# Second GCN edge stage: scaling of the nodes' own rows moved to ScalarE, their addition to TensorE

## The chip, the cores and the metric

The kernel runs on one core of a Trainium2 chip. The metric is device time in microseconds from the first to the last instruction of one execution of the whole program. Five engines work side by side, each with a queue of its own in program order: TensorE (matmuls into PSUM), VectorE and ScalarE (elementwise work), GpSimd (here gathers and scatters by index) and SyncE (SP, which issues the plain DMA transfers). They wait for one another through semaphores.

## The reference

A graph network in four parts over 50,000 nodes of 128 features and 25,000 edges (`src`, `dst`, sorted by `dst`), everything in float32: two GCN convolutions, two SAGE convolutions, three layers with edge attributes, four attention layers, with layernorm, relu and a residual between the parts. The part that matters here is the GCN with the residual and layernorm that follow it:

```python
def gcn_conv(x, W, b, src, dst, n_nodes):      # src, dst with a self-loop for each node
    xw = x @ W
    deg = segment_sum(ones, dst)
    dis = where(deg > 0, rsqrt(maximum(deg, 1e-12)), 0.0)
    msgs = (dis[src] * dis[dst])[:, None] * xw[src]
    return segment_sum(msgs, dst) + b

h = maximum(layernorm(x), 0)
x = x + gcn_conv(relu(gcn_conv(h, W1, b1)), W2, b2)
h = maximum(layernorm(x), 0)                   # goes on to the SAGE part
```

For a node with incoming edges the second convolution is thus the weighted sum over its edges, plus its own row times `dis * dis` (the self-loop, "own row" below), plus `b2`.

## The kernel before

The nodes with incoming edges take a path of their own: the edges lie in `T` = 196 tiles of 128, four tiles make a quad, and there are 49 quads, worked from the last to the first. Such nodes go through twelve stages in order (`KINDS`): a first one (X), C1 and C2 (the two GCN convolutions), S1 and S2 (SAGE), LA, LA, LB (edge attributes), GA three times and GZ (attention). A stage begins when the rows of the stage before are stored in DRAM, because it gathers from them (`stage_stored`, the gathers in line 1013).

In C2 a quad `n` goes through the engines like this (`h` is `n` modulo 2, for everything that has two buffers):

- GpSimd gathers the four tiles of source rows into `G`, which has room for all tiles of the stage, so that gathers run ahead of the sums.
- SP loads the quad's own rows into `OWNS[h]` (line 809) and its residual rows into the single buffer `XIN` (815), stores the new residual from `RB` (821) and the normalized rows from `GN` (830), quad after quad in this order.
- VectorE builds the selection matrices `LO`, `FS` and `S` two quads ahead in four pieces, s3 (lines 1393, 1400 and 1411), s2, s1, s0 (line 1411 each).
- TensorE (`tile`, `carries`): for each quad a matmul that puts the bias b2 into the sums' bank of PSUM, three matmuls with `FS` for sums that start in an earlier tile, four with `S`, then four with `LO` that add sums carried over from other tiles, from `CR`. In float32 each matmul but the bias is two instructions.
- ScalarE copies the first sums (65 rows) into `CR` ahead of the carries, and one row of the finished sums behind them (`carried`); in between it forms the square root of the variance (`sqrts`), and after that normalizes: four operations GN <- RB with relu, a scale and a bias per row (`scaled`).
- VectorE (`finish`): multiplies the own rows by `dis2` (L1514), waits for the sums, adds both into `U` (L1517), builds s3, adds the residual into `RB` (L1521), builds s2, takes the statistics of `RB` (1434, 1437) with s1 and s0 between, and forms `rs` and `nb` (1444, 1445) once ScalarE has the root. `step` issues an operation, then the work given as "meanwhile", and then waits for the operation's own end.

`RB`, `GN` and `XIN` are single buffers. Before L1521 of the next quad VectorE waits for the residual load, for the store of RB of the quad before, and for its four normalizations:

```python
dve.wait_ge(xin.sem, xin.at(s, n, "rows"))
dve.wait_ge(st_x.sem, st_x.at(s, n))
dve.wait_ge(ad.sem, ad.last(s, n, "g"))
```

ScalarE in C2 takes, for quad `n`: first sums of `n + 1`, root of `n`, last row of `n + 1`, normalization of `n`. TensorE takes the tiles and carries of `n + 1` in the turn of `n`. Stage C1, which works on turned sums, already has its own rows scaled on ScalarE and added by TensorE with the identity (`scale_own`, `sums_turned`).

Of the kernel before, what the change touches and what calls it, by code (L numbers as in the profile page):

```python
# [24 lines left out]
D = 128  # L25
# [74 lines left out]
def gnn_program(nc, a, out):  # L100
    f32, i32, bf16 = mybir.dt.float32, mybir.dt.int32, mybir.dt.bfloat16
    ALU, ACT, AX = mybir.AluOpType, mybir.ActivationFunctionType, mybir.AxisListType
    ds = bass.ds
    ctx = ExitStack()
    with ctx:
# [143 lines left out]
        OWNS = (OWN, F4)  # L249
# [77 lines left out]
        def steps(name, order, by=1, start=0):  # L327
# [6 lines left out]
        carry = steps("carry", {k: ("firsts", "t0") for k in AGG if k not in TURNED})  # L334
        summed = steps("summed", {k: four for k in TURNED})
        placed = steps("placed", {k: ("rows",) for k in TURNED})
        scaled_own = steps("scaled_own", {"C1": ("own",)})
        own_turned = steps("own_turned", {"S1": ("oT",)})
        own_kept = steps("own_kept", {"S1": ("oT",)})
        mprod = steps("mprod", {"LA": four, "LB": four, "GA": ("quad",), "GZ": four}, 1, 4)  # L340
# [7 lines left out]
        vd = steps("vd", {  # L348
            "X": ("stats", "aggr", "rs", "nb"),
            "C1": ("h1b",),  # L350
            "C2": ("own", "comb", "x", "stats", "aggr", "rs", "nb"),
            "S1": ("rB",),
            "S2": ("comb", "x", "stats", "aggr", "rs", "nb"),
            "LA": ("stats", "aggr", "rs", "nb"),
# [296 lines left out]
        def _(sp):  # L651
# [135 lines left out]
            for s, kind in STAGES[1:]:  # L787
# [14 lines left out]
                    sp.dma_start(eat[:, :], EAT[:, ds(quad(n) * QR, QR)]).then_inc(eas.sem, 16)  # L802

                def load_own(n, h):
                    used, step = {"S1": (own_turned, "oT"), "C1": (agg, "t0")}.get(kind, (vd, "comb"))
                    first = isinstance(n, int) and n < 2
                    sp.wait_ge(used.sem, used.at(s, 0) if first else used.at(s, n - 2, step))
                    w = GW if kind in ATTENDED else D
                    sp.dma_start(OWNS[h][:, :, 0:w], quad_rows(OWN_SRC[s], quad(n))).then_inc(own[h].sem, 16)
# [262 lines left out]
        def _(dve):  # L1072
# [431 lines left out]
            def finish(s, kind, n, h, ahead, turn=0):  # L1504
# [5 lines left out]
                else:  # L1510
                    A, U4, own4 = all_sums(h), by_bank(U[:, :, :]), by_bank(OWNS[h][:, :, 0:D])
                if kind == "C2":
                    dve.wait_ge(own[h].sem, own[h].at(s, turn, "rows"))
                    ins = v.tensor_tensor(own4, own4, wide(dis2[:, ds(Q4, 4)], D), ALU.mult)  # L1514
                    step(s, n, ins, "own")
                    aggregated(s, n)
                    step(s, n, v.tensor_tensor(U4, A, own4, ALU.add), "comb", s3)  # L1517
                    dve.wait_ge(xin.sem, xin.at(s, n, "rows"))
                    dve.wait_ge(st_x.sem, st_x.at(s, n))
                    dve.wait_ge(ad.sem, ad.last(s, n, "g"))  # L1520
                    step(s, n, v.tensor_tensor(RB[:, :, :], U[:, :, :], XIN[:, :, :], ALU.add), "x", s2)  # L1521
                    sums(s, n, RB, "", (s1,), (s0,))
                    coef(s, n)
                elif kind == "S2":
# [175 lines left out]
        def _(pe):  # L1700
# [137 lines left out]
            def tile(s, n, h, j, between=None):  # L1838

                kind = KINDS[s]  # L1840
                w = GW if kind in ATTENDED else D
                if j == 3:
                    if kind == "GA":
                        pe.wait_ge(mprod.sem, mprod.at(s, n, "quad"))
                    if kind == "GZ":
                        pe.wait_ge(mprod.sem, mprod.at(s, n, "t0"))

                    if kind in ("LA", "LB"):
                        pe.wait_ge(ad.sem, ad.at(s, n, "n") - 2 * len(ad.order[kind]))
                        mm(PS[:, 2 * h, :], ones_bias[:, :], eb2[:, s - 5, :, :].rearrange("p j c -> p (j c)"),  # L1850
                           True, False)
                    else:
                        pe.wait_ge(vd.sem, vd.at(s, n, "comb") - 2 * len(vd.order[kind]))
                        if kind == "C2":
                            mm(PS[:, 2 * h, :], ones_bias[:, :], eb2[:, 4, :, :].rearrange("p j c -> p (j c)"),
                               True, False)

                def rows_of(i):
                    if kind in ("LA", "LB"):
                        pe.wait_ge(mprod.sem, mprod.at(s, n, f"t{i}"))  # L1860
                    elif kind not in ATTENDED:
                        pe.wait_ge(gat[i].sem, gat[i].at(s, n, "rows"))
                    return G[:, ds(n * (-4) + (4 * LAST + i), 1), 0:w].rearrange("p t c -> p (t c)")

                pe.wait_ge(sel.sem, sel.at(s, n, f"t{j}"))
                if j == 3:
                    for i in (3, 2, 1):
                        at = FIRSTS * (i - 1)
                        r = mm(first_sums(kind, w), FS[:, h, at:at + FIRSTS], rows_of(i), i == 3, i == 1)
                    r.then_inc(rsum.sem, 1)  # L1870
                opens = kind not in ("C2", "LA", "LB") and (j == 3 or (j == 2 and kind not in ONE_BANK))
                mm(sums_of(kind, h, j, w), S[:, 4 * h + j, :], rows_of(j), opens, False)
                if between:
                    between()

            def carries(s, n, h):

                kind = KINDS[s]
                w = GW if kind in ATTENDED else D
                high = CARRY_ROW[4] + 1  # L1880
                pe.wait_ge(carry.sem, carry.at(s, n, "firsts"))
                for i in (3, 2, 1, 0):
                    closes = i == 0 or (i == 1 and kind not in ONE_BANK)
                    r = mm(sums_of(kind, h, i, w), LO[0:high, 4 * h + i, :], CR[0:high, h, 0:w], False, closes)
                r.then_inc(agg.sem, 1)
# [211 lines left out]
        def _(act):  # L2097
# [147 lines left out]
                        act.wait_ge(agg.sem, agg.at(s, n, "t0"))  # L2245
                        f(CR[row:row + 1, 1 - h, 0:w], sums_of(kind, h, j, w, 1), ACT.Copy).then_inc(carry.sem, 1)

            def finish(s, kind, n, h, ahead):

                late = not isinstance(n, int) or n > 0  # L2250

                if kind == "C2":
# [2 lines left out]
                    ahead(0)  # L2255
                    act.wait_ge(st_t.sem, st_t.at(s, n))
                    scaled(s, n, ACT.Relu)
                elif kind == "S2":
                    at = n if isinstance(n, int) else 2
                    ahead(3)  # L2260
# [60 lines left out]
            def turned_stage(s, kind):  # L2321
# [3 lines left out]
                    act.wait_ge(pd.sem, pd.at(s, n, "rA" if kind == "S1" else "rows"))  # L2325
                    f(RO[:, :, 0:D], bank(7), ACT.Copy).then_inc(ad.sem, 1)

                def scale_own(n, h, m):
                    Q4 = n * (-4) + 4 * LAST
                    act.wait_ge(own[h].sem, own[h].at(s, m, "rows"))  # L2330
                    for j in range(4):
                        row = OWNS[h][:, j, 0:D]
                        i = f(row, row, ACT.Copy, scale=dis2[:, ds(Q4 + j, 1)])
                    i.then_inc(scaled_own.sem, 1)

                def body_c1(n, h, m):
                    if among(n, -1):
                        out_rows(n - 1)
                    if among(n):
                        act.wait_ge(pd.sem, pd.at(s, n, "h1a"))  # L2340
                        f(H1T[:, 0, :], PS[:, 5, :], ACT.Relu, bias=b1[:, 0:1]).then_inc(ad.sem, 1)
                    if among(n, 3):
                        scale_own(n + 3, 1 - h, m + 1 + h)

                def body_s1(n, h, m):
                    if among(n):
# [46 lines left out]
            for s, kind in STAGES:  # L2393
# [7 lines left out]
                    turned_stage(s, kind)  # L2401
                    continue

                def quad(n, h, s=s, kind=kind):
                    at = n if isinstance(n, int) else 1
                    edge = kind in ("LA", "LB")

# [4 lines left out]
                            if j == 3 and edge and at < LAST - 1:  # L2412
                                edge_relu(s, n + 2)

                    finish(s, kind, n, h, next_tiles)
                    if kind == "LA" and at == LAST:
                        tail_out(s, n)
                    if kind == "GA" and at == LAST:
# [5 lines left out]
                if kind == "GZ":  # L2424
                    act.wait_ge(m_v.sem, m_v.at(0, ATTENTION.index(s), "weights"))
                    weighted(s, 0, 3, 2, 1, 0)
                    weighted(s, 1, 3, 2, 1, 0)
                carried(s, 0, 0, 3, 2, 1, 0)
                quad(0, 0)
                quad(1, 1)  # L2430
                quad(2, 0)
                with act.Fori(1, LAST // 2 - 1) as m:
                    quad(m * 2 + 1, 1)
                    quad(m * 2 + 2, 0)
                quad(LAST - 1, 1)
                quad(LAST, 0)

# [24 lines left out]
```

## Time and the profile before

| | |
|---|---|
| median of 3 runs | 6044.38 us (6036.24 to 6045.49) |
| profiled execution, its own time | 6039.01 us |
| its span in the trace | 6037.3 us |
| busy: TensorE, VectorE, GpSimd, ScalarE | 71%, 64%, 60%, 44% of the span |
| mean granted clock of TensorE | 0.878 |
| stage C2, first gather to the next stage's first gather | 1888.32 to 2189.40 us |

Times in the trace count from the start of the span. A row of the timeline has start, duration, engine, line, operation, output <- inputs, the number of instructions in the row, and in brackets the idle time of the engine before it with what ended that. PE is TensorE's matmul, DVE VectorE, ACT ScalarE, POOL GpSimd, SPq an issue by SyncE. Matmuls are recorded at line 1706 and ScalarE's operations at 2099, both helpers, so tiles tell them apart. A row by stretch has the stretch and its length, then the busy time (and number of instructions) of PE, PEld (weight loads), DVE, ACT and POOL, the granted clock, the mean busy share of the DMA engines, and GB/s.

### The profile page before, as it was taken

Reading aid. Unit: us, or ns where it says so; the run is one execution under the profiler, and the core shown is the slowest. Engines: PE = TensorE matmul, PEld = TensorE weight load, DVE = VectorE, ACT = ScalarE, POOL = GpSimd, SP = SyncE. Lnnn points to the kernel's source line nnn. Section 1 sums busy time; section 2 is a strip of 40 time slices with the busy share of each in tenths; the row PEclk is TensorE's granted clock in tenths of the full one; section 3 lists DMA queues with packets and bytes.
Section 4 is the critical chain, followed back from the end, with each engine's and each line's share of the span. In section 5 each row is a group of like instructions: output and inputs, shape, how many; then the busy total and the mean of one; then the engine's idle time right before and its main releaser. Section 6 shows DMA issues by size and latency. Waiting matters only on the chain. (4 is left out here: it accounts for less than half of the span.)

```text
span 6037.3 us, 124057 instructions
## 1 busy us (share of the span) xinstructions
PE 4279.2 (71%) x28221; PEld 3601.8 (60%) x28462; DVE 3841.6 (64%) x13671; ACT 2662.5 (44%) x6722; POOL 3601.5 (60%) x4389
## 2 busy tenths in 40 slices
PE   3777777777798679778989777667865865840365
PEld 2555555555586567667888666556765864840254
DVE  5666666666666876676666677328635933975465
ACT  2555555555443433456666566323332332320243
POOL 3444444444476757675756670575575666667687
PEclk9888888988898889999999888889998998975666
DMA  2444444444455867784433453783594486469332
GB/s 81 145 151 149 153 154 154 154 150 149 130 149 164 228 187 206 202 233 122 115 100 115 121 147 100 214 253 87 148 289 122 113 248 204 107 224 389 95 104 81
DMA packets 1087163, 971.96 MB, mean 161 GB/s; under 512 B 113212, under 2 KB 845969, under 8 KB 1087031
## 3 DMA queue, kind: packets, MB, share of 16 engines
q1 hardware_dynamic: 992950, 805.93, 43.0%
q0 software_dynamic: 94080, 164.48, 10.7%
q8 instruction: 57, 0.93, 0.1%
q14 instruction: 76, 0.61, 0.0%
HBM read 489.22 MB, written 484.70 MB: 161 GB/s over the span
## 5 line engine op out<-in xcount | busy, mean ns | idle before, releaser
L1013 POOL DMA_INDIRECT G<-table,idx_all x1568 | 1545.3, 986 | 855.0 <-issue 482.1
L1013 POOL DMA_INDIRECT G<-table,idx_l x588 | 592.1, 1007 | 310.2 <-issue 178.2
L1706 PE MATMUL PS<-G,S 128*128 (+2 forms) x3528 | 659.1, 298 | 14.7 <-DVE S L1411 6.9
L1706 PE MATMUL PS<-CR,LO 97*128 97x128 f32 (+1 forms) x3528 | 526.8, 297 | 143.5 <-ACT CR L2099 143.2
L963 POOL DMA_INDIRECT XIN<-in_x,idx_x x196 | 188.9, 964 | 689.0 <-ACT GN L2099 542.2
L1706 PEld LDWEIGHTS PS<-CR,LO 97*128 97x128 f32 x3528 | 477.6, 209 | 168.8 <-ACT CR L2099 168.5
L1706 PEld LDWEIGHTS PS<-G,S 128*128 128x128 f32 x3528 | 561.0, 212 | 25.7 <-DVE S L1411 11.7
L2099 ACT ACTIVATE CR<-PS 65x128 f32<-65x128 f32 (+1 forms) x882 | 236.4, 268 | 718.8 <-PE PS L1706 714.4
L1706 PE MATMUL PS<-G,FS 128*65 (+2 forms) x2646 | 419.4, 298 | 185.0 <-DVE den L1549 127.1
L1703 PE MATMUL PS<-ident,G 128*128 128x128 f32 x1372 | 244.0, 290 | 357.8 <-ACT G L2099 329.3
L1706 PE MATMUL PS<-WX,OT 128*128 128x132 f32 (+1 forms) x2744 | 471.0, 293 | 13.5 <-ACT OT L2099 12.9
L1706 PEld LDWEIGHTS PS<-G,FS 128*65 128x65 f32 x2646 | 329.3, 150 | 248.0 <-issue 214.3
L1703 PEld LDWEIGHTS PS<-ident,G 128*128 128x128 f32 x1372 | 162.1, 147 | 476.0 <-issue 423.3
L1706 PEld LDWEIGHTS PS<-WX,OT 128*128 128x128 f32 x2744 | 396.8, 205 | 25.0 <-ACT OT L2099 20.9
L2099 ACT ACTIVATE G<-G 128x128 f32<-128x128 f32 x784 | 323.1, 482 | 165.9 <-DVE G L1238 105.6
L1706 PE MATMUL PS<-UT,w 128*128 128x512 f32 x492 | 376.2, 909 | 15.5 <-ACT UT L2099 14.5
L2099 ACT ACTIVATE RO<-PS 128x512 f32<-128x512 f32 (+1 forms) x441 | 264.4, 600 | 168.8 <-PE PS L1706 133.7
L1706 PE MATMUL PS<-w,H1T 128*128 128x128 f32 x2352 | 292.1, 278 | 54.5 <-DVE H1T L1273 52.5
L1393 DVE TENSOR_TENSOR LO<-iota_row,relK 128x512 f32<-128x512 f32 x441 | 329.4, 747 | 0.0
L1217 DVE BATCH_NORM_STATS2 G<-G 128x6 f32<-128x128 f32 x1176 | 251.8, 276 | 106.4 <-DMA G<-in_x 106.4
L1409 DVE TENSOR_SCALAR S<-iota_row,rel 128x128 f32<-128x128 f32 x980 | 319.4, 338 | 0.0
L1706 PEld LDWEIGHTS PS<-w,H1T 128*128 128x128 f32 x2352 | 275.7, 193 | 68.1 <-issue 68.0
(339 smaller groups left out, 10486.2 us busy)
## 6 DMA issues: line engine op xcount, KB each, us to landing
table<-G SPq DMA_DIRECT2D x392, 256.0 KB, 2.7
table<-RO SPq DMA_DIRECT2D x343, 260.0 KB
table<-RO SPq DMA_DIRECT2D x245, 256.0 KB
XIN<-xrows SPq DMA_DIRECT2D x196, 256.0 KB
F<-table SPq DMA_DIRECT2D x168, 260.0 KB
table<-OWN SPq DMA_DIRECT2D x147, 260.0 KB
xrows<-RB SPq DMA_DIRECT2D x147, 256.0 KB
OWN<-table SPq DMA_DIRECT2D x124, 260.0 KB
```

The lines of the kernel that those rows point to most:

```text
L963: g.indirect_dma_start(M[:, j, :], None, x, bass.IndirectOffsetOnAxis(ap=idx_x[:, t:t + 1], axis=0)).then_inc(gat[j].sem, 16)
L1013: g.indirect_dma_start(G[:, t, 0:w], None, TAB[s], bass.IndirectOffsetOnAxis(ap=idx[:, t:t + 1], axis=0)).then_inc(gat[t % 4].sem, 16)
L1217: i = v.bn_stats(PST[k][:, j, :], PX[k][q[2]][:, j, :])
L1393: v.tensor_tensor(LO[:, 4 * h:4 * h + 4, :], iota_row[:, :].unsqueeze(1).to_broadcast([P, 4, P]), wide(relK[:, ds(Q4, 4)], P), ALU.is_equal)
L1409: i = v.tensor_scalar(to, iota_row[:, :], rel[:, ds(Q4 + j, 1)], None, ALU.is_equal)
L1703: return nc.tensor.transpose(o, i, ident[0:k, 0:k])
L1706: return nc.tensor.matmul(o, l, r, start=start, stop=stop)
L2099: return nc.scalar.activation(o, i, fn, **kw)
```

## The change

In C2 the own rows are multiplied by `dis2` on ScalarE: four operations a quad, two quads ahead, behind the normalization of quad `n`; the first two quads' before the stage's first copy. TensorE adds them to the sums with four matmuls whose stationary operand is the identity, before the carries. VectorE loses L1514 and L1517; L1521 takes the sums from PSUM, and s3 is built behind L1521. TensorE's wait for a free bank and SP's wait before a load of own rows follow the new last readers. `scale_own` moves out of the C1 code with its index as an argument. The diff, cut to its core:

```diff
-        scaled_own = steps("scaled_own", {"C1": ("own",)})
+        scaled_own = steps("scaled_own", {"C1": ("own",), "C2": ("own",)})
...
-            "C2": ("own", "comb", "x", "stats", "aggr", "rs", "nb"),
+            "C2": ("x", "stats", "aggr", "rs", "nb"),
...
                 def load_own(n, h):
-                    used, step = {"S1": (own_turned, "oT"), "C1": (agg, "t0")}.get(kind, (vd, "comb"))
+                    used, step = {"S1": (own_turned, "oT"), "C1": (agg, "t0"), "C2": (agg, "t0")}.get(kind, (vd, "comb"))
...
                 if kind == "C2":
-                    dve.wait_ge(own[h].sem, own[h].at(s, turn, "rows"))
-                    ins = v.tensor_tensor(own4, own4, wide(dis2[:, ds(Q4, 4)], D), ALU.mult)
-                    step(s, n, ins, "own")
                     aggregated(s, n)
-                    step(s, n, v.tensor_tensor(U4, A, own4, ALU.add), "comb", s3)
                     dve.wait_ge(xin.sem, xin.at(s, n, "rows"))
                     dve.wait_ge(st_x.sem, st_x.at(s, n))
                     dve.wait_ge(ad.sem, ad.last(s, n, "g"))
-                    step(s, n, v.tensor_tensor(RB[:, :, :], U[:, :, :], XIN[:, :, :], ALU.add), "x", s2)
+                    step(s, n, v.tensor_tensor(RB[:, :, :], A, XIN[:, :, :], ALU.add), "x", s3, s2)
                     sums(s, n, RB, "", (s1,), (s0,))
                     coef(s, n)
...
-                        pe.wait_ge(vd.sem, vd.at(s, n, "comb") - 2 * len(vd.order[kind]))
+                        used = "x" if kind == "C2" else "comb"
+                        pe.wait_ge(vd.sem, vd.at(s, n, used) - 2 * len(vd.order[kind]))
...
                 high = CARRY_ROW[4] + 1
+                if kind == "C2":
+                    pe.wait_ge(scaled_own.sem, scaled_own.at(s, n, "own"))
+                    for i in (3, 2, 1, 0):
+                        mm(sums_of(kind, h, i, w), ident[:, :], OWNS[h][:, i, 0:D], False, False)
                 pe.wait_ge(carry.sem, carry.at(s, n, "firsts"))
...
+            def scale_own(s, n, h, m):
+                Q4 = n * (-4) + 4 * LAST
+                act.wait_ge(own[h].sem, own[h].at(s, m, "rows"))
+                for j in range(4):
+                    row = OWNS[h][:, j, 0:D]
+                    i = f(row, row, ACT.Copy, scale=dis2[:, ds(Q4 + j, 1)])
+                i.then_inc(scaled_own.sem, 1)
...
                     act.wait_ge(st_t.sem, st_t.at(s, n))
                     scaled(s, n, ACT.Relu)
+                    if not isinstance(n, int) or n < LAST - 1:
+                        scale_own(s, n + 2, h, m + 1)
...
+                if kind == "C2":
+                    scale_own(s, 0, 0, 0)
+                    scale_own(s, 1, 1, 0)
                 carried(s, 0, 0, 3, 2, 1, 0)
```

## Rows read from the trace of the kernel before

**Rows 1.** Head of the page.

```profile
span 6037.3 us, 124057 instructions
```

**Rows 2.** Busy us (instructions) by stretch; stages C1, C2, S2 in order.

```profile
1720.00:1760.00 40.00, 40.00 (x275) 32.85 (x274) 26.80 (x79) 18.57 (x44) 30.57 (x31) 1.00 0.57 148
...
2000.00:2040.00 40.00, 28.62 (x161) 24.19 (x161) 34.40 (x133) 15.66 (x48) 30.63 (x31) 0.83 0.81 229
...
2480.00:2720.00 240.00, 176.41 (x1428) 167.95 (x1428) 186.71 (x754) 139.15 (x375) 179.83 (x178) 0.97 0.82 231
```

**Rows 3.** Timeline at the two ends of C2 and the start of S1.

```profile
1888.08 0.38 SPq L809 DMA_DIRECT2D OWN<-table  x1
1888.32 0.94 POOL L1013 DMA_INDIRECT G<-table,idx_all  x1 [19.27 <-DMA table<-RO]
...
1891.09 0.69 DVE L1514 TENSOR_TENSOR OWN<-OWN,dis 128x512 f32<-128x512 f32 x1 [4.80 <-DMA OWN<-table]
...
1899.48 0.68 DVE L1521 TENSOR_TENSOR RB<-U,XIN 128x512 f32<-128x512 f32 x1
...
2146.02 0.94 POOL L1013 DMA_INDIRECT G<-table,idx_all  x1 [0.30 <-issue]
...
2189.40 0.94 POOL L1013 DMA_INDIRECT G<-table,idx_all  x1 [42.43 <-DMA table<-GN]
```

**Rows 4.** Timeline of VectorE and ScalarE in mid-stage, some two quads of C2.

```profile
2039.75 0.69 DVE L1514 TENSOR_TENSOR OWN<-OWN,dis 128x512 f32<-128x512 f32 x1 [0.48 <-issue]
...
2042.27 0.68 DVE L1521 TENSOR_TENSOR RB<-U,XIN 128x512 f32<-128x512 f32 x1
...
2045.38 1.65 ACT L2099 ACTIVATE GN<-RB,nb,rs 128x128 f32<-128x128 f32 x4 [0.23 <-DVE nb L1445]
...
2046.42 0.69 DVE L1517 TENSOR_TENSOR U<-PS,F 128x512 f32<-128x512 f32 x1 [0.29 <-DVE F L1514]
...
2046.93 0.26 ACT L2099 ACTIVATE CR<-PS 65x128 f32<-65x128 f32 x1
2047.03 0.68 DVE L1393 TENSOR_TENSOR LO<-iota_row,relK 128x512 f32<-128x512 f32 x1
...
2047.95 0.68 DVE L1521 TENSOR_TENSOR RB<-U,XIN 128x512 f32<-128x512 f32 x1
...
2051.50 0.69 DVE L1514 TENSOR_TENSOR OWN<-OWN,dis 128x512 f32<-128x512 f32 x1 [0.48 <-issue]
```

**Rows 5.** The same stretch: the carries of two quads on TensorE.

```profile
2041.16 1.16 PE L1706 MATMUL PS<-CR,LO 97*128 97x128 f32 x8 [1.42 <-ACT CR L2099]
...
2047.24 2.08 PE L1706 MATMUL PS<-CR,LO 97*128 97x128 f32 x8 [1.84 <-ACT CR L2099]
```

**Rows 6.** Waits from 1900 to 2180: us in total, times, longest.

```profile
ACT sd L2099 <- DVE mv L1437: 148.7, 48, 3.5
...
PE PS L1706 <- ACT CR L2099: 58.8, 41, 1.9
```

**Rows 7.** Timeline of the last three quads of C2.

```profile
2170.92 0.39 SPq L830 DMA_DIRECT2D table<-GN  x1
...
2176.64 0.69 DVE L1521 TENSOR_TENSOR RB<-U,XIN 128x512 f32<-128x512 f32 x1 [0.62 <-DMA xrows<-RB]
...
2179.70 1.65 ACT L2099 ACTIVATE GN<-RB,nb,rs 128x128 f32<-128x128 f32 x4 [0.28 <-DVE nb L1445]
...
2181.47 0.69 DVE L1521 TENSOR_TENSOR RB<-U,XIN 128x512 f32<-128x512 f32 x1 [0.49 <-ACT GN L2099]
```

**Rows 8.** Timeline of C1: own rows scaled, added, and the next matmuls.

```profile
1766.23 1.28 ACT L2099 ACTIVATE F<-F,dis 128x128 f32<-128x128 f32 x4
...
1767.06 1.06 PE L1706 MATMUL PS<-ident,OWN 128*128 128x128 f32 x8
...
1767.95 1.95 PE L1706 MATMUL PS<-w,H1T 128*128 128x128 f32 x16
```

**Rows 9.** Timeline of TensorE in S2: the carries after their wait.

```profile
2606.97 1.16 PE L1706 MATMUL PS<-CR,LO 97*128 97x128 f32 x8 [1.51 <-ACT CR L2099]
```

More of the change, by code:

```diff
@@ L2246, in carried, with finish @@
                         f(CR[row:row + 1, 1 - h, 0:w], sums_of(kind, h, j, w, 1), ACT.Copy).then_inc(carry.sem, 1)
-            def finish(s, kind, n, h, ahead):
+            def scale_own(s, n, h, m):
[5 more added lines that the diff above has]
+                i.then_inc(scaled_own.sem, 1)
+            def finish(s, kind, n, h, m, ahead):
                 late = not isinstance(n, int) or n > 0
@@ L2326, in out_rows @@
                     f(RO[:, :, 0:D], bank(7), ACT.Copy).then_inc(ad.sem, 1)
[L2328 to L2334, printed above, removed]
                 def body_c1(n, h, m):
@@ L2342, in body_c1 @@
                     if among(n, 3):
-                        scale_own(n + 3, 1 - h, m + 1 + h)
+                        scale_own(s, n + 3, 1 - h, m + 1 + h)
                 def body_s1(n, h, m):
@@ L2402, in _, with quad @@
                     continue
-                def quad(n, h, s=s, kind=kind):
+                def quad(n, h, m, s=s, kind=kind):
                     at = n if isinstance(n, int) else 1
@@ L2413, in next_tiles @@
                                 edge_relu(s, n + 2)
-                    finish(s, kind, n, h, next_tiles)
+                    finish(s, kind, n, h, m, next_tiles)
                     if kind == "LA" and at == LAST:
@@ L2427, in _ @@
                     weighted(s, 1, 3, 2, 1, 0)
+                if kind == "C2":
+                    scale_own(s, 0, 0, 0)
+                    scale_own(s, 1, 1, 0)
                 carried(s, 0, 0, 3, 2, 1, 0)
-                quad(0, 0)
-                quad(1, 1)
-                quad(2, 0)
+                quad(0, 0, 0)
+                quad(1, 1, 0)
+                quad(2, 0, 1)
                 with act.Fori(1, LAST // 2 - 1) as m:
[L2433 to L2436, printed above, removed]
+                    quad(m * 2 + 1, 1, m)
+                    quad(m * 2 + 2, 0, m + 1)
+                quad(LAST - 1, 1, LAST // 2 - 1)
+                quad(LAST, 0, LAST // 2)
 _INS = ["x", "src", "dst", "edge_attr_16", "L0_gnn_W1", "L0_gnn_b1", "L0_gnn_W2", "L0_gnn_b2",
```

## Prediction

> **What bounds the kernel now.** The page gave the span [rows 1]; as one stage alone is touched, I went on to the busy times by stretch, then the timeline of that stage, its waits, and two other stages. The second edge stage, C2, runs from its first gather at 1888.32 to the first gather of the next stage at 2189.40, which waits for C2's last stored rows: 301 us, 5% of the span [rows 3]. In 40 us of it VectorE is busy for 34.4, GpSimd for 30.6, TensorE for 28.6 at a granted clock of 0.83, ScalarE for 15.7 [rows 2]. The timeline shows the beat: from one L1514 to that of two quads later it is 11.75 us, 5.875 a quad [rows 4], and 49 quads make 288 of the 301 us. VectorE hardly idles inside a quad: its stops of 0.48 us before L1514 and 0.29 before L1517 are the loop's turn and a step's wait for its own result. So VectorE's row of operations sets the beat. GpSimd's last of 196 gathers starts at 2146.02; with 0.94 that is 258.6 us for all, 5.28 a quad, ahead of the sums [rows 3].
>
> **A ring lies close behind.** RB is one buffer. VectorE writes it in L1521 (its start is called x here), takes statistics, forms rs and nb; ScalarE then reads RB in four normalizations (GN), and the next L1521 waits for these (`ad.last(s, n, "g")`). In the quad whose x is 2042.27, GN runs from 2045.38 to 2047.03, so it ends 4.76 us after x; the next x is at 2047.95, 5.68 after [rows 4]. Today 0.92 us are to spare, filled by L1517 and selections. At the stage's end, where selections are gone, the ring shows: L1521 at 2181.47 starts 0.12 us after the GN from 2179.70 ended, and is put down to it [rows 7].
>
> **What goes.** L1514 and L1517, 0.69 us each, with their stops of 0.29 and, every second quad, 0.48 [rows 4]: 1.38 + 0.29 + 0.24 = 1.9 us a quad on VectorE. If VectorE's own row were all, a quad would then take 4.0 us.
>
> **What moves.** The three selections called s3 (L1393, L1400, one L1411) stood between L1517 and L1521. They now come after L1521 and before the statistics, so into the ring. From 2047.03 to 2047.95 they take 0.92 us [rows 4]. Nothing absorbs them: another L1411 (s2) already stands behind L1521 and covers its latency. The ring becomes 4.76 + 0.92 + 0.12 = 5.80 us, and that is all the removal can give: 0.075 us over 48 intervals, **3.6 us**; a few early quads wait for gathers and gain nothing, so I take 3. VectorE then stands about 1.9 us in each quad, waiting for GN, and its busy share falls from 86% to about 63%.
>
> **What is added on ScalarE.** Four scaled copies a quad, two quads ahead, behind GN and ahead of the copy of the first sums (CR, 65 rows). In C1 the same four take 1.28 us [rows 8]. The 148.7 us in which ScalarE waits for statistics [rows 6] hold them, so their own cost is nothing; with that cover gone it would be 49 x 1.28 = 63 us. Queued behind them is that CR copy, so the carries on TensorE come later (next part). At the stage's start two such groups stand ahead of the first copy: 0 to 2.6 us once; I take 0, because ScalarE has nothing else to do until the first gathers land.
>
> The Trainium skill (ScalarE: Activation LUTs, Rules for kernel authors) gives multiplications to VectorE. The rows agree that ScalarE is dearer, 1.28 against 0.69 us, and by the rule the difference, 49 x 0.59 = 29 us, would be lost; the trace gives that only if ScalarE is on the path, which is the second case below.
>
> **What is added on TensorE.** Four matmuls a quad with the identity (eight instructions), before the four carries, behind a new wait for the scaled rows. In C1 such a group holds the queue for 0.89 us, from 1767.06 to the next group at 1767.95 [rows 8]. Queued behind the wait are the carries of that quad and then the tiles of the next; who waits is ScalarE, whose copy of the last sums row (CR, one row) needs the carries and stands before GN in its queue. That is a second ring: GN, scalings, identity group, carries, CR row, GN. Laid against x = 0, GN of the quad before starts at -1.77 (1.65 and 0.12); the next ScalarE operation starts 1.55 us after GN's start (2045.38 to 2046.93 [rows 4]), so at -0.22; the rows are scaled at 1.06; 0.89 for the identity group and 1.16 for carries at the full clock [rows 5, 8] give 3.11, some 3.2 with the wake-up; the CR row, if like the other CR copy's 0.26, gives 3.5. GN is due at 3.11 (2042.27 to 2045.38) + 0.92 = 4.03. At full clock this ring is hidden by 0.5 us. At half it isn't: carries took 2.08 us [rows 5], the identity group would take between 0.89 doubled and the carries' 2.08, together 3.9 to 4.2 instead of 2.05, and GN starts 1.3 to 1.6 us late; I take 1.4. Today a slow carry costs nothing: TensorE waits 58.8 us in C2 for ScalarE's CR [rows 6].
>
> **How often the clock is at half** I take from the nearest stages. C1, with TensorE always busy, shows 1.00 and C2 0.83; S2, the edge stage built as C2 will be (one run of matmuls, one wait of 1.51 us for CR [rows 9]), shows 0.97 [rows 2]. C2 would wait 5.80 less some 3.8 us of work, about 2 us: longer than S2. Between 0.83 and 0.97 I take 0.90. With levels of 2.4 and 1.2 GHz that is a fifth of the time at half; a fifth of 48 quads by 1.4 us is 13 us, and as a slow stretch need not cover both groups I take **10 us**. The bounds are 0 (always full) and, as today (a third at half), 16 quads by 1.6, 26 us.
>
> **The other waits.** TensorE's bank is now free at L1521 instead of L1517; TensorE comes to it some 3 us after x, so nothing. The load of own rows waits for the carries two quads back instead of L1517, which are earlier, and SP issues it behind the store of GN, under 1 us after x. At the stage's start one landed 3.0 us after its issue at 1888.08 [rows 3]; ScalarE wants it 4.03 + 1.55 us after x: hidden by some 1.5 us, and late it would enter the second ring. The store of RB has to land before the next L1521. At the stage's end L1521 at 2176.64 was held by it, 5.72 us after SP issued the store of GN at 2170.92 [rows 7]. SP stores GN, loads own rows and XIN, stores RB in this order, and GN now ends 0.12 before x; so this gives 5.6 us from x to x, hidden by 0.2. In mid-stage the gathers share the DMA engines (share 0.81 [rows 2]); if that makes it 0.15 us too long in each quad it costs 7 us. I take 0 and keep the 7 for the range.
>
> **Sum.** The profiled execution took 6039.0 us (span 6037.3 [rows 1] and 1.7 around it): 6039.0 - 3 + 10 = 6046. The runs' median lies 5.4 above it, so **6051 us**, 0.1% more than 6044.4. A change under 0.2%, 12 us, can't be told from none here.
>
> **The cases.**
>
> 1. *The beat passes to the ring through RB, and TensorE comes late in some quads: 6051*, by itself 6040 to 6056. For it: the wait for GN is in the code and on the last quad's row. Chance 0.55.
>
> 2. *TensorE sets the beat.* Identity group and carries are late at half clock in more quads, or the store of RB adds its 7 us. With 11 quads late by 1.4 (15 us, less the 3 gained) it decides; with 26 us, the clock as today, it is 6044 - 3 + 26 = 6067, with the store 6074, with 30 quads late 6083. For it: the group is the first work after the longest wait that TensorE has in a quad. Against it: TensorE has more work than before, and S2 holds 0.97. Chance 0.37.
>
> 3. *VectorE's row is all, and the gathers become the bound.* If the wait for GN didn't hold, VectorE would need 4.0 us, and the gathers' 5.28 a quad would decide. The first quad needed 11.2 us from its first gather to L1521 at 1899.48; three more gathers of 1.25 are 3.75 of it, so 7.4 from the start of a quad's last gather. With the last at 2146.02, and 7.9 us from the last L1521 (2181.47) to the next stage's gather, the stage would end at 2161 instead of 2189, 28 us less: **6016** [rows 3, 7]. Against it: the ring of 5.80. Chance 0.08. The Trainium skill (Perfetto Trace Analysis, Identifying the Most-Contended Engine) says to relieve the engine with the highest occupancy first; VectorE is that, and the rule points to this case. The trace speaks against it, because what is left of VectorE's quad ends in a wait for ScalarE.
>
> That the change doesn't do what it says is no case of its own: with the clock always full the ring alone gives 6041, inside case 1.
>
> **The numbers.** Faster 0.08 (case 3), same 0.55 (case 1), slower 0.37 (case 2). The range leaves out case 3 and the upper end of case 2: 6034 to 6080.
>
> **What the profile after would show.** L1514 and L1517 gone. L1521 idle before it by about 1.9 us a quad, 90 us in all, put down to ACT GN. L1521 to L1521 5.80 us in quads at full clock, about 7 in those at half. ScalarE with 196 scalings, its one-row CR copy waiting for TensorE in slow quads alone. Granted clock near 0.90 in C2, the identity group waiting some 2 us for the scaled rows. The last gather still near 2147. Wrong would be: a beat under 5.7 (the ring is shorter than counted), one-row CR waits in most quads (case 2), or L1521 put down to the store of RB.

## The result and the profile after

The changed kernel took 6068.91 us (median of 5 runs, 6063.4 to 6075.95), the kernel before beside it 6041.83: a ratio of 1.0048, 95% interval 1.0037 to 1.006. It is slower by half a per cent, 27 us. The profiled execution has a span of 6067.0 us against 6037.3 [rows 1]. In the changed kernel the one addition that VectorE still makes, L1521 before, is L1517; its start is again called x.

The timeline of GpSimd in the changed kernel, at the two ends of C2:

```profile
1892.16 0.94 POOL L1013 DMA_INDIRECT G<-table,idx_all  x1 [18.02 <-DMA table<-RO]
...
2144.53 0.99 POOL L1013 DMA_INDIRECT G<-table,idx_all  x1 [0.30 <-issue]
...
2210.49 0.94 POOL L1013 DMA_INDIRECT G<-table,idx_all  x1 [64.97 <-DMA table<-GN]
```

From the first gather of C2 to that of S1, C2 now lasts 318.3 us; it was 301.1 [rows 3]. The gathers end as early as before, so 65 us instead of 42 pass between the last one and the next stage's first. The stage is held up behind the gathers, 17.2 us in one pair of profiles. From the first x (1903.40) to the last (2203.22) the 48 intervals take 299.8 us, 6.25 a quad, where it was 5.875.

Busy us (instructions) by stretch of C2 in the changed kernel, PE, PEld, DVE, ACT, POOL, then granted clock, DMA share and GB/s:

```profile
2000.00:2040.00 40.00, 28.13 (x188) 26.33 (x190) 23.73 (x110) 21.54 (x68) 30.54 (x32) 0.86 0.80 223
```

VectorE's busy time in 40 us fell from 34.40 us to 23.73, as it should [rows 2]; ScalarE's rose by 5.9. No engine is full. So the waits have to be read, from 1900 to 2180 (us in total, times, longest):

```profile
ACT sd L2100 <- DVE mv L1437: 103.7, 44, 3.3
...
DVE RB L1517 <- DMA xrows<-RB: 44.3, 18, 3.0
DVE RB L1517 <- ACT GN L2100: 43.4, 22, 3.0
PE PS L1702 <- ACT OWN L2100: 41.0, 20, 2.8
...
PE PS L1702 <- ACT F L2100: 33.2, 20, 2.4
DVE RB L1517 <- ACT CR L2100: 25.4, 5, 13.3
ACT CR L2100 <- PE PS L1702: 12.5, 9, 4.2
```

VectorE waits before nearly every x, and two causes stand there with about the same total: GN, which was forecast, and the store of RB, which was put at nothing. They don't weigh the same. An addition that GN alone holds, in a quad in which nothing is late, waits 1.71 us (the 2034.97 and 2054.67 below). That leaves 43.4 - 22 x 1.71 = 5.8 us of loss with GN, and 44.3 - 18 x 1.71 = 13.5 us with the store. The timeline shows a quad of the second kind (start, duration, engine, line; SPq is a DMA issued by SyncE):

```profile
2054.16 0.48 ACT L2100 ACTIVATE GN<-RB,nb,rs 128x128 f32<-128x128 f32 x1
...
2054.67 0.40 SPq L830 DMA_DIRECT2D table<-GN  x1
2054.67 0.69 DVE L1517 TENSOR_TENSOR RB<-PS,XIN 128x512 f32<-128x512 f32 x1 [1.71 <-ACT GN L2100]
...
2055.36 0.40 SPq L809 DMA_DIRECT2D OWN<-table  x1
...
2055.86 1.16 PE L1702 MATMUL PS<-F,ident 128*128 128x128 f32 x8 [1.56 <-ACT F L2100]
2055.94 0.41 SPq L815 DMA_DIRECT2D XIN<-xrows  x1
...
2056.53 0.40 SPq L821 DMA_DIRECT2D xrows<-RB  x1
2056.86 1.06 PE L1702 MATMUL PS<-CR,LO 97*128 97x128 f32 x8
...
2058.71 1.65 ACT L2100 ACTIVATE GN<-RB,nb,rs 128x128 f32<-128x128 f32 x4 [0.22 <-DVE nb L1445]
...
2061.65 0.69 DVE L1517 TENSOR_TENSOR RB<-PS,XIN 128x512 f32<-128x512 f32 x1 [2.98 <-DMA xrows<-RB]
```

TensorE is quick here and GN ends at 2060.36. VectorE could go on then, 5.69 us after x. But SyncE issued four transfers in a row: GN's store at x, the own rows 0.69 later, XIN, and RB's store 1.86 after x. The next addition came 5.12 us after that last issue, 6.98 after x. A quad of the first kind, some quads earlier:

```profile
2034.97 0.69 DVE L1517 TENSOR_TENSOR RB<-PS,XIN 128x512 f32<-128x512 f32 x1 [1.71 <-ACT GN L2100]
...
2036.16 2.08 PE L1702 MATMUL PS<-OWN,ident 128*128 128x128 f32 x8 [2.85 <-ACT OWN L2100]
...
2038.03 1.92 PE L1702 MATMUL PS<-CR,LO 97*128 97x128 f32 x8
...
2039.98 0.27 ACT L2100 ACTIVATE CR<-PS 1x128 f32<-1x128 f32 x1 [1.49 <-PE PS L1702]
...
2040.27 1.65 ACT L2100 ACTIVATE GN<-RB,nb,rs 128x128 f32<-128x128 f32 x4
...
2041.95 0.69 DVE L1517 TENSOR_TENSOR RB<-PS,XIN 128x512 f32<-128x512 f32 x1 [2.98 <-ACT GN L2100]
```

Identity group and carries take 3.8 us from start to end instead of the 2.1 of the other quad, the one-row copy CR waits for them, and GN starts 5.30 us after x instead of 4.04.

Counted quad by quad in the timeline, GN starts more than 0.1 us later than 4.03 after x in 8 of 48 quads, 7.3 us in all; waits that go on after GN's end make 18.9 us. (The last interval is shorter than 5.71, so the two come to a little more than the loss over all 48.) TensorE's part is the smaller one.

### The profile page after: what moved, and what is told of

The parts are those of the page before. It is cut to its first block and busy times, and to the rows that moved or that the text cites. A ratio compares the mean times of both kernels' runs of the same rounds, so it can differ in the third digit from the quotient of the medians.

```text
span 6067.0 us, 124907 instructions
## 1 busy us (share of the span) xinstructions
PE 4294.1 (71%) x28591; PEld 3627.8 (60%) x28854; DVE 3777.0 (62%) x13573; ACT 2717.1 (45%) x6918; POOL 3596.9 (59%) x4389
## 5 line engine op out<-in xcount | busy, mean ns | idle before, releaser
L1702 PE MATMUL PS<-G,S 128*128 (+2 forms) x3528 | 638.3, 293 | 8.9 <-DMA G<-table,idx_all 4.1
L1702 PE MATMUL PS<-CR,LO 97*128 97x128 f32 (+1 forms) x3528 | 513.5, 292 | 79.9 <-ACT CR L2100 79.4
L1702 PEld LDWEIGHTS PS<-G,S 128*128 128x128 f32 x3528 | 548.3, 209 | 13.1 <-issue 7.5
L1702 PE MATMUL PS<-UT,w 128*128 128x512 f32 x492 | 377.8, 913 | 17.7 <-ACT UT L2100 17.3
```

Of the source, the lines that this page charges most:

```text
L1702: return nc.tensor.matmul(o, l, r, start=start, stop=stop)
```

## Experiments

The theory after this reading: with nothing late the beat is the ring through RB, 5.71 us; 25.7 us are lost over 48 times that, some to late TensorE and the larger part to the store out of RB, a buffer that exists once. The runs take one cause away at a time. Their edits are shown shortened to the lines that matter. The kernel before took between 6042 and 6069 us on the chips used, so expectations in absolute us are to be read by their distance from 6042 (before) or 6069 (after). What is compared is the ratio on one chip, C2 from its first gather to that of S1, the beat (first x to last, by 48), and the clock granted from 1920 to 2140.

| kernel | ratio to before (95%) | C2 us | beat us | clock |
|---|---|---|---|---|
| before, first profile | | 301.1 | 5.875 | 0.81 |
| c_before | 1.0002 (0.9993 to 1.001) | 300.5 | 5.840 | 0.80 |
| after, first profile | 1.0048 (1.0037 to 1.006) | 318.3 | 6.246 | 0.88 |
| c_after | 1.0044 (1.0031 to 1.0057) | 320.8 | 6.295 | 0.84 |
| e1_two_rb | 1.0021 (1.0012 to 1.003) | 308.8 | 6.025 | 0.90 |
| e2_no_own_add | 1.0027 (1.0015 to 1.0039) | 313.7 | 6.178 | 0.76 |
| e3_both | 1.0008 (0.9999 to 1.0016) | 303.7 | 5.962 | 0.78 |
| e4_vector_adds | 1.0001 (0.9992 to 1.0009) | 300.6 | 5.865 | 0.81 |
| e8_two_rb_two_xin | 0.9989 (0.9981 to 0.9998) | 306.4 | 5.957 | 0.90 |
| e9_sp_order | 1.0065 (1.0053 to 1.0077) | 333.6 | 6.564 | 0.83 |
| e12_fill | 0.9985 (0.9976 to 0.9994) | 295.0 | 5.728 | 1.00 |
| e13_no_own_two_two | 0.9984 (0.9975 to 0.9993) | 295.2 | 5.761 | 0.84 |
| e10_best | 0.9958 (0.9944 to 0.9971) | 275.5 | 5.315 | 0.89 |
| e14_fill_gn_free | 0.9953 (0.9939 to 0.9966) | 277.8 | 5.326 | 1.00 |

**Both kernels again.**

> The kernel before once more, unedited, for its profile on the chip of these runs and for the spread of a ratio that should be 1. Expected: ratio 1.000 with an interval of some 0.1%; C2 301 us and 5.875 us from add to add as in its first profile. If C2 differs by more than 2 us between two profiles of one kernel, single profiles can't carry differences of that size.

> The changed kernel once more, unedited, on the chip of these runs. C2 took 17.2 us longer in its first profile, the median of its runs 27 us. If the other 10 us belong to the change, the ratio is 1.0045 again and other stages are longer than in the repeated kernel before; if they are chance, C2 is 17 us longer again, the other stages agree and the ratio is near 1.0028.

C2 repeats within 0.6 us in the kernel before and 2.5 us in the changed one, and differs between them by 17.2 and 20.3 us. The ratio repeats too: 26.7 us on this chip, 18.8 to 34.6 by its interval, which holds the 20.3. Most of what the change does is in C2; the 6 to 10 us by which the medians differ more are taken up at the end.

**Two buffers for RB.**

```
+ RBS = (RB[:, :, :], UT[:, :].rearrange("p (j c) -> p j c", j=4))
- dve.wait_ge(st_x.sem, st_x.at(s, n))
+ dve.wait_ge(xs[h].sem, xs[h].at(s, turn))        # store of two quads before
- v.tensor_tensor(RB[:, :, :], A, XIN[:, :, :], ALU.add)
+ v.tensor_tensor(RBS[h], A, XIN[:, :, :], ALU.add)
```

> The changed kernel with a second buffer beside RB in C2 (UT, which is free there), used in turn; VectorE's add now waits for the store of two quads before, and still for the normalizations (GN) of the quad before. Everything else stays. In the changed kernel's profile 48 intervals from add to add took 299.8 us; 48 at the ring through GN of 5.71 would be 274.1, so 25.7 us are lost. Of these, adds put down to the store of RB (19, 47.7 us idle, less 1.71 each) hold 15.2 us, up to 20.5 with the four at 3.0 that are put down to a copy at the same moment. Theory (two causes, store and late TensorE): 15 to 20 us go, 6049 to 6054, with no wait for the store left and 7 to 13 intervals near 7 us, each with a late TensorE. Rival A (TensorE alone is late, the store only lands at the same time): 6069, the same intervals, now put down to GN. Rival B (the store alone): all 25.7 go, 6043, all intervals 5.71.

The waits for the store are gone, so that cause is real, and rival A, by which nothing would change, falls. But C2 lost only 9.5 us (from 318.3; 12.0 from 320.8), less than the 15 to 20 expected, because another wait took over in 13 quads. (By the ratios, 1.0048 or 1.0044 to 1.0021, the whole kernel gained 14 to 16 us.) The timeline, VectorE and SyncE:

```profile
2052.03 0.69 DVE L1522 TENSOR_TENSOR RB<-PS,XIN 128x512 f32<-128x512 f32 x1 [1.71 <-ACT GN L2105]
...
2053.29 0.41 SPq L820 DMA_DIRECT2D XIN<-xrows  x1
...
2058.39 0.69 DVE L1522 TENSOR_TENSOR UT<-PS,XIN 128x512 f32<-128x512 f32 x1 [2.36 <-DMA XIN<-xrows]
```

XIN exists once as well: its load can't start before x has read it, is issued 1.26 us after x, and landed 5.10 us after that. It had hidden behind the store.

**No identity group; and both edits.** The first is the changed kernel without these lines, the second has the two buffers for RB besides:

```
- pe.wait_ge(scaled_own.sem, scaled_own.at(s, n, "own"))
- for i in (3, 2, 1, 0):
-     mm(sums_of(kind, h, i, w), ident[:, :], OWNS[h][:, i, 0:D], False, False)
```

> The changed kernel without TensorE's four matmuls with the identity and its wait for the scaled rows; ScalarE still scales. The own rows are left out of C2's sums, so the output is not the reference's. Theory (two causes): TensorE's part of the 25.7 us lost goes, 5 to 11 us, 6058 to 6064, and waits for the store stay in about 20 quads. Rival A (TensorE alone): 6043, intervals 5.71. Rival B (the store alone): 6069, no change.

> Both edits together: two buffers for RB, and no matmuls with the identity (own rows left out of C2's sums). Theory: nothing but the ring through GN is left, all intervals 5.71, C2 some 25.7 us shorter than in the changed kernel (318.3 to 293), and 6043 in all. If the profiles' differences outside C2 between the two kernels (about 10 us, in the first stage and LB) are chance of single executions and not the change's doing, the total is 6033 instead. Rival (ring of 5.80 as predicted, or ScalarE's scalings delay GN): intervals 5.8 or more.

Without the group C2 lost 4.6 to 7.1 us against the two profiles of the changed kernel, and 24 waits for the store stayed between 1920 and 2180. With both edits intervals of 5.71 and of 6.0 to 6.5 alternate, 19 of the 48 put down to XIN, and C2 missed the expected 293 by 11 us. So neither cause alone makes the loss, and there was a third behind them.

**VectorE adds, ScalarE scales.** Half of the change:

```
+ step(s, n, v.tensor_tensor(U4, A, own4, ALU.add), "comb", s3)   # before x
- v.tensor_tensor(RB[:, :, :], A, XIN[:, :, :], ALU.add), "x", s3, s2
+ v.tensor_tensor(RB[:, :, :], U[:, :, :], XIN[:, :, :], ALU.add), "x", s2
```

> Half of the change: ScalarE scales the own rows two quads ahead, but VectorE adds them as before, with the three selections behind that add and ahead of the wait for GN; TensorE has no identity group; one RB. VectorE's row is 5.875 less 0.69 for the scaling and its share of stops, about 5.0 us; x to GN to x is 4.76 + 0.12 = 4.9; gathers need 5.28 a quad. Theory (the store of RB is a cause of its own): beat between 5.28 and 5.9, with some adds put down to the store, total 6020 to 6040. Rival A (store no cause): beat 5.28 to 5.35, C2 near 275 us, total 6015 to 6020. Rival B (ScalarE's scalings are on the path): no better than before, 6042 or more.

The beat, 5.865, is in the theory's span but at its upper end, and the total is no better than before, where 2 to 22 us of gain were expected. The waits of VectorE from 1890 to 2205:

```profile
DVE RB L1519 <- DMA xrows<-RB: 38.3, 37, 1.9
```

Here GN holds x up once, for 1.2 us, and 37 of 49 additions are put down to the store of RB. VectorE's own row, by the working above some 5.0 us a quad, no longer sets the beat, and the beat stays where it was. The kernel before shows this wait in 4 quads of the same stretch, so it stood close to the same limit. With one buffer each, nothing that is taken from VectorE comes through here.

**Two buffers for RB and XIN.** As in the first run, and:

```
+ XINS = (XIN[:, :, :], OT[:, :].rearrange("p (j c) -> p j c", j=4))
+ sp.wait_ge(vd.sem, vd.at(s, 0) if first else vd.at(s, n - 2, "x"))   # load two quads ahead
+ sp.dma_start(XINS[h], quad_rows(X_SRC[s], quad(n))).then_inc(xi[h].sem, 16)
```

> The changed kernel with two buffers each for RB (with UT) and for XIN (with OT), so that neither the store of one quad nor the load of the next has to land within one beat; VectorE still waits for GN of the quad before, TensorE still adds the own rows. Theory (transfers into single buffers make most of the loss): the excess over 5.71 falls from 25.7 us to what late TensorE leaves, 3 to 8 us; C2 296 to 301; total level with the kernel before or up to 0.1% faster. Rival A (TensorE's late quads hide behind the transfers and come out in full, as the loads of XIN came out when the store was gone): 8 to 15 us of excess, C2 301 to 308. Rival B (the next transfer takes over, own rows or GN's store): waits of ScalarE for one of these in many quads.

```profile
DVE UT L1534 <- ACT GN L2117: 48.3, 24, 3.5
DVE RB L1534 <- ACT GN L2117: 46.3, 24, 2.6
```

All 48 waits are GN's, and no transfer is left (behind the stage's start ScalarE waits twice for own rows, 1.2 us). C2 is 12 to 14 us shorter than in the changed kernel: that is what the transfers cost on balance. 11.9 us of excess over 5.71 remain, in 14 intervals over 5.9, as rival A had it: late TensorE comes out in full once the transfers no longer cover it. Counted quad by quad as above, late GN is 11.3 us here (7.3 in the changed kernel) and waits beyond GN 0.4 (18.9). C2, 306.4, is 5.9 us longer than in c_before, while the total is 0.11% less, 6.7 us; so some 12.6 us would have to be gained outside C2 (below).

**SyncE's order.**

```
- load_own(n + 2, h); load_x(n + 1); store_x(n); store(n)
+ store_x(n); load_x(n + 1); load_own(n + 2, h); store(n)      # C2 only
```

> The changed kernel with only the order of SyncE's issues in C2 changed: GN's store, RB's store, load of XIN, load of the own rows, instead of GN's store, own rows, XIN, RB's store. RB's store is then issued some 1.2 us earlier after the add, XIN as late as now, the own rows 1.2 later. Theory (each issue of about 0.6 us that stands ahead of a transfer makes its landing later): waits for RB's store fall to nearly none, those for XIN come out as they did with two buffers for RB; C2 305 to 311. The own rows then land near 6.8 us after the add against 5.6 wanted, which may give some back through ScalarE. Rival (the transfers share the same DMA engines, so their order changes nothing): C2 315 to 320, as in the changed kernel.

Neither: C2 grew to 333.6 us. Waits from 1920 to 2140:

```profile
DVE RB L1522 <- ACT GN L2105: 53.4, 17, 4.1
PE PS L1707 <- ACT F L2105: 52.0, 16, 3.8
...
DVE RB L1522 <- DMA XIN<-xrows: 39.4, 16, 2.7
ACT CR L2105 <- PE PS L1707: 28.4, 19, 2.6
ACT F L2105 <- DMA F<-table: 25.4, 17, 1.9
```

The order matters, for no wait for RB's store is left and those for XIN come out, as expected. But the own rows are now last, ScalarE waits for them 1.5 us in each of 17 quads, TensorE waits for ScalarE, and GN is late behind both. So all the transfers of a quad stand near their limit here, and of the two orders tried each only chooses which one is late.

**A fill for TensorE's wait, and no identity group, both with two buffers each.**

```
+ for i in range(4):
+     mm(PS[:, 7, 0:D], ident[:, :], ident[:, :])   # read by nobody
  pe.wait_ge(scaled_own.sem, scaled_own.at(s, n, "own"))
```

> The changed kernel with two buffers each for RB and XIN, and in every quad of C2 four more matmuls with the identity into a bank that C2 doesn't use, ahead of TensorE's wait for the scaled rows; their result is read by nobody. They fill some 0.9 us of the 1.5 us and more that TensorE waits there. With two buffers each, C2 took 306.4 us, its granted clock was 0.89, and 11.9 us were lost over the ring of 5.71, all in quads in which GN came late. Theory (late quads are those in which TensorE ran the identity group and the carries at half clock after its longest wait): clock 0.95 or more, under 4 us lost, C2 295 to 299, total 0.9975 to 0.9990 of the kernel before. Rival A (GN is late for another reason): C2 304 to 308. Rival B (the fill itself holds up the carries): more than 308.

> The changed kernel with two buffers each for RB and XIN, and without TensorE's identity matmuls and their wait (the own rows are left out of C2's sums, so the output is not the reference's). Theory (the identity group makes GN late): at most 2 of the 11.9 us over the ring of 5.71 stay, C2 294 to 298, the clock back near 0.85, and the loss of the change in C2 is then accounted for in full: ring of 5.71, late TensorE, and transfers. Rival (ScalarE's scalings, or the removed operations' place, make GN late): C2 302 or more.

The kernel with the fill: TensorE's timeline, then busy times and clock from 1920 to 2140:

```profile
2056.24 1.06 PE L1719 MATMUL PS<-ident 128*128 128x128 f32 x8
2058.22 1.16 PE L1719 MATMUL PS<-OWN,ident 128*128 128x128 f32 x8 [0.92 <-ACT OWN L2119]
2059.22 1.06 PE L1719 MATMUL PS<-CR,LO 97*128 97x128 f32 x8
```

```profile
1920.00:2140.00 220.00, 179.65 (x1478) 169.97 (x1498) 146.37 (x657) 135.75 (x422) 158.50 (x165) 1.00 0.85 232
```

With four more matmuls a quad the clock is granted in full, the idle stretch ahead of the group falls from 1.5 to 1.0 us on the mean, and 0.9 of the 11.9 us remain. C2, 295.0 us, is that of the kernel without any identity group, 295.2, where 2.4 us remain instead of the 2 at most that were expected, 1.9 of them in two early intervals. So the identity group, with the carries behind it, makes GN late, and only where they run at half clock: at full clock they are still there, and GN is late by more than 0.2 us in one quad, the first.

**Two versions meant to win.** The first lets VectorE add, the second TensorE; both have two buffers each and wait for GN of two quads before, so that the ring of 5.71 goes; the second has the fill.

```
- dve.wait_ge(ad.sem, ad.last(s, n, "g"))
+ dve.wait_ge(ad.sem, ad.last(s, n, "g") - 2)
```

> A version meant to be faster than both: ScalarE scales the own rows, VectorE adds them as before (with three selections behind that add and in the shadow of the wait), two buffers each for RB and XIN, and VectorE waits for GN of two quads before. No identity group. VectorE's own row is 5.875 less 0.69 and its stops, near 5.0; the gathers need 5.28 a quad. Theory: the beat falls to the gathers, 5.28 to 5.4, C2 274 to 282, total 0.9955 to 0.9970 of the kernel before. Rival A (GN is a single buffer too: with the beat at 5.28 its store must land within 3.6 us of its issue, which the next GN then waits for): beat 5.5 to 5.8 with waits of ScalarE for the store of GN, C2 287 to 298. Rival B (own rows late, as in the run with VectorE's adds where ScalarE waited 8.5 us for them): waits of ScalarE for OWN or F in many quads.

> The changed kernel, TensorE adding the own rows, with two buffers each for RB and XIN, four idle matmuls a quad ahead of TensorE's wait, and VectorE waiting for GN of two quads before instead of one. The ring through RB of 5.71 us is then gone. What is left: gathers 5.28 a quad, VectorE's row 4.0, and the ring from GN through the scalings, identity group, carries and the copy of the last sums row back to GN, which in the working of the prediction is 1.55 + 1.28 + 0.89 + 1.16 + 0.2 + 0.26 = 5.3 at full clock. Theory: beat 5.3 to 5.45, C2 276 to 284, total 0.9955 to 0.9975 of the kernel before, level with the version in which VectorE adds (0.9958). Rival (with the transfers closer together, or the fill now on the path, the ring from GN to GN is longer than counted): beat 5.5 or more, C2 286 or more.

TensorE's waits from 1890 to 2180 in the first; then VectorE's in the second, and the second's busy times and clock from 1920 to 2140:

```profile
PE PS L1721 <- DMA G<-table,idx_all: 76.3, 62, 12.9
PE PS L1721 <- ACT CR L2115: 13.8, 19, 1.3
```

```profile
DVE RB L1534 <- ACT CR L2119: 53.6, 25, 15.4
DVE UT L1534 <- ACT CR L2119: 25.7, 24, 1.2
```

```profile
1920.00:2140.00 220.00, 195.39 (x1607) 182.85 (x1607) 155.86 (x699) 147.47 (x453) 163.37 (x165) 1.00 0.89 246
```

Both come to the pace of the gathers: beats of 5.315 and 5.326 against 5.28 counted from their issue, C2 275.5 and 277.8, all as expected (the second's ratio is a little better than its 0.9955 to 0.9975). They are 0.42% and 0.47% faster than the kernel before, and their intervals overlap, so which of them is better is not settled. In the first TensorE waits mostly for gathers. In the second each addition waits for the copy of the sums, with TensorE at full clock; the ring through ScalarE and TensorE was counted at 5.3 as well, and which of the two sets its beat isn't separated. The rivals of the first, a single GN buffer or late own rows, show only as short waits of ScalarE: 1.5 us once for GN's store in the second, 17.3 us in all for own rows in the first.

## Why the prediction was right or wrong

The time, 6068.9, lies inside the range of 6034 to 6080 but not at 6051. The likeliest case, no measurable change, did not come; the second, with chance 0.37, did, in both of its halves at once, but with their weights the other way round: the store was its small half and became the large one. That the range holds the time is partly luck. Its upper part was made for 26 us of late TensorE, which cost 5 to 9 in the changed kernel; transfers well above their bound of 7 and 6 to 10 us outside C2 filled it.

1. **VectorE's 1.9 us and their fate: right.** They went, and VectorE's row then ended in waits. The third case (VectorE's row alone, 6016) needed the wait for GN to fall; that wait was there. The Trainium skill (Perfetto Trace Analysis, Identifying the Most-Contended Engine) points to the engine with the highest occupancy. Here that engine was relieved, from 34.4 to 23.7 us of 40, and the kernel became half a per cent slower.
2. **The ring through RB, 5.80: nearly right.** It measured 5.71 in undisturbed quads. GN ended as counted, 5.68 to 5.69 after x; what was too long is the step from GN's end to x, 0.12 taken from the stage's last quad and 0.03 here (2054.64 to 2054.67). The gain of 3 us is 5.3 (295.2 against 300.5).
3. **ScalarE's scalings at nothing: right.** With no identity group and no transfer in the way, C2 shows the plain ring.
4. **TensorE late at half clock, 10 us: right in mechanism, and near in size.** GN came 1.26 us late in the quad shown (1.3 to 1.6 forecast), the clock in C2 was 0.90 in the run that lets it be seen alone (0.90 forecast), and the loss 11.2 us (306.4 less 295.2). The sum agrees better than its factors: 14 intervals are late there by 0.8 on the mean, where a fifth of 48 quads by 1.4 was worked out. In the changed kernel itself a part of it is hidden behind the transfers: taking the group out saved 4.6 to 7.1 us there, and GN is late by 7.3 and 8.8 us in its two profiles.
5. **"The store of RB ... hidden by 0.2 ... I take 0 and keep the 7 for the range": the step that failed.** It is 11.9 to 14.4 us (318.3 or 320.8 less 306.4), for the store and the load of XIN behind it; read in the two profiles of the changed kernel, the waits beyond GN are 18.9 and 19.3 us. The 5.6 us from x to x came from the stage's end, from GN's store to L1521 in 5.72 us [rows 7], where no gathers run; the same distance in mid-stage, in the quad shown, is 6.98. The bound of 0.15 us a quad had no row under it: it is 0.25 to 0.3 over all 48 by the first figures, and 1.3 in the longest of the quads that it hits. The load of XIN was not costed at all.

The trace of before held what was needed (SyncE, in the quad whose x is 2042.27 in [rows 4]):

```profile
2040.98 0.40 SPq L830 DMA_DIRECT2D table<-GN  x1
...
2042.98 0.40 SPq L815 DMA_DIRECT2D XIN<-xrows  x1
...
2043.56 0.40 SPq L821 DMA_DIRECT2D xrows<-RB  x1
```

There SyncE issued GN's store at 2040.98, 1.29 us ahead of the x at 2042.27, XIN at 2042.98 and RB's store at 2043.56, and the next x came at 2047.95: 4.97 us were left for the one and 4.39 for the other, and from GN's store to that x it is 6.97, not the 5.72 of the stage's end. With GN's store at x itself, the rest of SyncE's row moves back: XIN is issued 1.27 and RB's store 1.86 after x, and a beat of 5.71 leaves them 4.44 and 3.85, half a microsecond less. That they had landed in time in nearly every quad before said only that they took less than 4.97 and 4.39, not that they would fit into less.

Why 5.71 and longer intervals alternate shows in the quad ahead of the one shown with the result:

```profile
2047.66 0.40 SPq L830 DMA_DIRECT2D table<-GN  x1
...
2048.96 0.69 DVE L1517 TENSOR_TENSOR RB<-PS,XIN 128x512 f32<-128x512 f32 x1 [3.00 <-ACT CR L2100]
...
2049.85 0.39 SPq L815 DMA_DIRECT2D XIN<-xrows  x1
...
2050.55 0.40 SPq L821 DMA_DIRECT2D xrows<-RB  x1
```

An addition that a transfer holds up comes after GN's end, so GN's store is issued well ahead of it, here by 1.30 us. SyncE's row then runs early: XIN is issued 0.89 and RB's store 1.59 after x, both land in time, and the next x, 2054.67, follows after 5.71. With it GN's store falls on x again, the issues come at 1.27 and 1.86, and the next x, 2061.65, is late once more. (The 3.00 us before 2048.96 are put down to a copy that stands there at the same moment.)

By the same runs the account of C2, from c_before to c_after, is: ring -5.3, late TensorE +11.2, transfers +14.4, together +20.3 us. That they make up the whole is so by construction, as each is the step from one run to another, each with one profile; the split holds in this order of removal, and as each cover hides part of the others, another order gives other shares.

What stays open is outside C2. The medians differ by 27 us, C2 by 17 and 20. In the first pair of profiles the other stages together are 12.4 us longer in the changed kernel (spans 6037.3 and 6067.0), in the second pair 3.7 us shorter (6056.6 and 6073.2), so these profiles show no steady cost outside C2. For the kernel with two buffers each the total is 6.7 us lower with C2 5.9 longer. Other stages vary from profile to profile by as much: LB, a later stage that the edits don't touch, took 462.0 to 482.2 us in the profiles of these runs, least in just that kernel. Whether this is chance of one execution or goes with each kernel was not tried.

## What to carry to other kernels

When an engine is relieved, look for each buffer of its stage that exists once and count the whole loop through it, in the queue's order and with landing times from a stretch as busy as the one in question; slack of one engine can be slack of a queue as well. A loss with several covers shows only the outermost: take the waits away one after another, as each run may bring out the next. A new group of matmuls behind a wait has to be priced at both clock levels, and idle matmuls in the wait can be the cheaper work.

## What the runs showed of the hardware

Transfers of 256 KB, four issued within 1.9 us by SyncE beside the gathers, let the reader of the third or fourth go on 5.1 us after its issue (2053.29 to 2058.39, 2056.53 to 2061.65). In the kernel before, the addition at 2047.95 started 4.39 us after RB's store was issued at 2043.56, without a wait for it.

TensorE's clock rose with work that nobody needed: at 0.90 with a wait of 1.5 us on the mean in each quad (72.7 us in 47), it was granted in full, 1.00, from 1920 to 2140 with a fill that left about 1 us of wait. Eight instructions of the identity group took 1.16 us at the one level and 2.08 at the other.
